# Output gathers on a kept copy of x1, a written-out first pair, and layer norms in another order

### What does this kernel compute?

```python
# layer 0
h = jnp.maximum(_layernorm(x, axis=-1), 0.0)
x = x + (jnp.einsum('nm,bmo->bno', adj, h @ weight) + bias)
# layer 1
h = jnp.maximum(_layernorm(x, axis=-1), 0.0)
def step(h, _):                       # five times
    m = jnp.einsum('nm,bmd->bnd', adj, h)
    av = jnp.concatenate([m, m], axis=-1)
    u3 = h @ u3_w.T + u3_b
    z = jax.nn.sigmoid(av @ w3_w.T + w3_b + u3)
    r = jax.nn.sigmoid(av @ w4_w.T + w4_b + u3)
    hv = jnp.tanh(av @ w5_w.T + w5_b + (r * h @ u5_w.T + u5_b))
    return (1.0 - z) * h + z * hv
x = x + h                             # h after the five steps
```

### Which lines change?

- The first pair's rounds stand outside the hardware loop, which now runs over pairs 1 to 6.
- ScalarE copies x1 into `y` (`keep_x1`) and `output` adds the turned state to that copy. `output` of slot 0 now stands at the end of the last step of slot 1, that of slot 1 at the end of the first step of the next pair; before, each stood ahead of a `layer_sum` or behind the last `rest_m` of a layer round.
- `first_h` stands ahead of `layer_sum` (slot 0) or behind `rest_m` (slot 1) instead of ahead of the product with r. The halves of `round_y1` and `rest_y1` of slot 1 alternate with the copies and sums of the first step.
- Layer 0's norm of slot 1 moves: in the prologue its statistics stand before the top factor is read and its normalisation before the weights are scaled; at borders its statistics, its rounding and its rest move to the two last steps of the pair.
- In the prologue VectorE normalises half 0 of the first layer 1 input, GpSimd half 1.

```diff
@@ -244,13 +245,17 @@
                     step(p, 1 + i, 0)
                     step(p, 1 + i, 1)
 
-            for slot in range(2):
-                layer(0, slot)
-            with eng.Fori(0, PAIRS - 1) as p:
+            def pair(p):
                 middle(p)
                 for slot in range(2):
                     step(p, END, slot)
                     layer(p + 1, slot)
+
+            for slot in range(2):
+                layer(0, slot)
+            pair(0)
+            with eng.Fori(1, PAIRS - 1) as p:
+                pair(p)
             middle(PAIRS - 1)
             for slot in range(2):
                 step(PAIRS - 1, END, slot)
@@ -375,9 +380,13 @@
                                                ).then_inc(turned[half], 16)
 
             def turn_first(p, slot):
-
                 n = n_layer(p, slot)
                 for half in range(2):
+                    if not is_start(p):
+
+                        sp.wait_ge(turned_hi[slot][half], 16 * STEPS * p)
+                        sp.wait_ge(turned_lo[slot][half], 16 * STEPS * p)
+                        sp.sem_inc(turn_asked, 1)
                     for done, source, dest, landed in (
                             (nh_hi_done, nh_hi[slot], h16_hi[slot], first_hi_in[slot]),
                             (nh_lo_done, nh_lo[slot], h16_lo[slot], first_lo_in[slot])):
@@ -387,23 +396,25 @@
                                                flat(source, half)).then_inc(landed[half], 16)
 
             def layer(p, slot):
-                if not is_start(p):
-                    turn(p - 1, END, slot, n_step(p - 1, END, slot))
                 if slot == 1:
                     turn_first(p, 0)
                     if not is_start(p):
-                        store(p - 1, 1)
+                        store(p - 1, 0)
+                if not is_start(p):
+                    turn(p - 1, END, slot, n_step(p - 1, END, slot))
 
             def step(p, t, slot):
                 if layer_before(p, t, slot) is None:
                     turn(p, t if slot == 1 else 0, 1 - slot, n_step(p, t, slot) - 1)
-                if is_end(t) and slot == 1:
+                if is_end(t) and slot == 1 and is_final(p):
                     store(p, 0)
                 if is_first(t) and not is_final(p):
                     sp.wait_ge(nh_lo_done, 2 * n_layer(p, slot) + 2)
                     load_x(p + 1, slot)
                 if is_first(t) and slot == 0:
                     turn_first(p, 1)
+                    if not is_start(p):
+                        store(p - 1, 1)
 
             all_rounds(sp, layer, step)
             store(PAIRS - 1, 1)
...
@@ -437,16 +448,16 @@
                                         b0_rows[:, :].unsqueeze(1).to_broadcast([P, BLOCKS, D]), op=ALU.add
                                         ).then_inc(x_biased, 1)
 
-            def normalise1(p, slot):
-
-                n = n_layer(p, slot)
-                pool.wait_ge(moment_op[1], MOMENT_OPS * (n + 1))
+            def normalise1(p, slot, halves=range(2)):
+
+                pool.wait_ge(moment_op[1], MOMENT_OPS * (n_layer(p, slot) + 1))
                 pool.sem_inc(moment_asked, 1)
-                for b in range(BLOCKS):
-                    last = nc.gpsimd.tensor_scalar(x_in[slot][:, b, :], x1[slot][:, b, :], rstd[slot][:, b:b + 1],
-                                                   shift[slot][:, b:b + 1], ALU.mult, ALU.add)
-                    if b % HB == HB - 1:
-                        last.then_inc(y1_ready, 1)
+                for half in halves:
+                    for b in range(half * HB, (half + 1) * HB):
+                        last = nc.gpsimd.tensor_scalar(x_in[slot][:, b, :], x1[slot][:, b, :],
+                                                       rstd[slot][:, b:b + 1], shift[slot][:, b:b + 1],
+                                                       ALU.mult, ALU.add)
+                    last.then_inc(y1_ready[half], 1)
 
             def layernorm1(p, slot):
 
@@ -482,19 +493,24 @@
                                                    ALU.mult, ALU.mult)
                 last.then_inc(w_scaled, 1)
 
-            layernorm0(0, 0)
+            for slot in range(2):
+                layernorm0(0, slot)
             scale_weights()
-            layernorm0(0, 1)
             pool.wait_ge(b0_in, 16)
             for slot in range(2):
                 bias_x(0, slot)
-            normalise1(0, 0)
-            with pool.Fori(0, PAIRS - 1) as p:
+            normalise1(0, 0, [1])
+
+            def pair(p):
                 normalise1(p, 1)
                 for slot in range(2):
                     layernorm0(p + 1, slot)
                     bias_x(p + 1, slot)
                 layernorm1(p + 1, 0)
+
+            pair(0)
+            with pool.Fori(1, PAIRS - 1) as p:
+                pair(p)
             normalise1(PAIRS - 1, 1)
 
         @block.tensor
...
@@ -718,12 +734,23 @@
                     nc.scalar.activation(flat(ny_hi[slot], half), flat(y[slot], half), ACT.Relu
                                          ).then_inc(ny_hi_done, 1)
 
+            def round_y1_half(p, slot, half):
+
+                act.wait_ge(y1_ready[half], n_layer(p, slot) + 1)
+                nc.scalar.activation(flat(nh_hi[slot], half), flat(x_in[slot], half), ACT.Relu
+                                     ).then_inc(nh_hi_done, 1)
+
             def round_y1(p, slot):
 
                 for half in range(2):
-                    act.wait_ge(y1_ready, 2 * n_layer(p, slot) + half + 1)
-                    nc.scalar.activation(flat(nh_hi[slot], half), flat(x_in[slot], half), ACT.Relu
-                                         ).then_inc(nh_hi_done, 1)
+                    round_y1_half(p, slot, half)
+
+            def keep_x1(p, slot):
+
+                act.wait_ge(x1_ready, 2 * n_layer(p, slot) + 2)
+                if not is_final(p):
+                    act.wait_ge(ny_lo_done, 2 * n_layer(p + 1, slot) + 2)
+                nc.scalar.activation(y[slot][:, :, :], x1[slot][:, :, :], ACT.Copy).then_inc(x1_kept, 1)
 
             def round_h(q, slot):
 
...
@@ -758,23 +784,24 @@
                 g = g_layer(p, slot)
                 if not is_start(p):
                     q = n_step(p - 1, END, slot)
+                    if slot == 1:
+                        round_y1(p, 0)
                     candidate(q)
                     round_m(g, 0)
                     round_h(q, slot)
                     if slot == 0:
-                        round_y0(p, 1)
-                    else:
-                        round_y1(p, 0)
-                else:
-                    if slot == 0:
-                        round_weights()
+                        keep_x1(p - 1, 0)
+                    round_m(g, 1)
+                elif slot == 0:
+                    round_weights()
                     round_m(g, 0)
-                round_m(g, 1)
-                if is_start(p) and slot == 0:
                     round_y0(0, 1)
+                    round_m(g, 1)
                     round_turned_weights()
                     act.wait_ge(bias_done, 1)
-                elif is_start(p):
+                else:
+                    round_m(g, 0)
+                    round_m(g, 1)
                     round_y1(0, 0)
 
             def step(p, t, slot):
@@ -786,11 +813,12 @@
                 round_m(g, 1)
                 if before is None:
                     act.wait_ge(r_sum, 2 * q)
-                copy_hu(q)
-                if is_first(t) and slot == 0:
-                    round_y1(p, 1)
-                if is_end(t) and slot == 0 and not is_final(p):
-                    round_y0(p + 1, 0)
+                for half in range(2):
+                    copy_hu(q, half)
+                    if is_first(t) and slot == 0:
+                        round_y1_half(p, 1, half)
+                if is_end(t) and not is_final(p):
+                    round_y0(p + 1, slot)
                 for half in range(2):
                     c = cols(half)
                     act.wait_ge(r_sum, 2 * q + half + 1)
@@ -806,6 +834,8 @@
                     last = nc.scalar.activation(z[slot][:, c], ps_u[half][:, :], ACT.Sigmoid,
                                                 bias=bias[:, BZ:BZ + 1], scale=w_inv[:, GATES:GATES + 1])
                 last.then_inc(z_ready, 1)
+                if is_end(t) and (slot == 1 or is_final(p)):
+                    keep_x1(p, slot)
 
             all_rounds(act, layer, step)
             candidate(QS * PAIRS - 1)
@@ -833,6 +863,8 @@
                 for k in range(2):
                     nc.vector.tensor_scalar(top_diag[:, k, :], ident[:, :], tops[:, k:k + 1], None, ALU.mult
                                             ).then_inc(top_op, 1)
+                dve.wait_ge(x_loaded[1], 16)
+                statistics(0, 1, range(HB))
                 dve.wait_ge(top_spread, 1)
                 nc.vector.tensor_reduce(top[:, :], ps_m[0][:, 0:2 * P].rearrange("p (k n) -> p k n", k=2),
```

(85 more changed lines are left out.)

### What did one profiled run look like?

How to read it: one execution, slowest core, us unless ns; L and a number is a source line. 1 busy time by engine, 2 the same in 40 slices (tenths; PEclk the granted TensorE clock), 3 DMA queues, 4 the chain that set the end, 5 groups by cost and what they waited for, 6 DMA issues and landing times.

```text
span 1634.8 us, 23757 instructions
## 1 busy us (share of the span) xinstructions
PE 1569.5 (96%) x7471; PEld 722.0 (44%) x7471; DVE 1102.5 (67%) x1978; ACT 781.6 (48%) x1234; POOL 367.5 (22%) x821
## 2 busy tenths in 40 slices
PE   5699999999999999999999999999999999999997
PEld 4344444444444444444444444444444444444443
DVE  6577567776677666777666766677666775666566
ACT  3155544555445544354544455345553555445554
POOL 4335003430125202061020800226002350030000
PEclk8899999999999999999999999999999999999999
DMA  3121112111122111311113111221112211121111
GB/s 145 26 52 26 39 40 65 39 39 26 39 64 46 31 32 32 79 37 32 32 32 83 26 39 26 48 67 39 26 35 68 51 26 39 39 51 27 39 26 52
DMA packets 214228, 71.74 MB, mean 44 GB/s; under 512 B 208192, under 2 KB 209088, under 8 KB 214208
## 3 DMA queue, kind: packets, MB, share of 16 engines
q1 hardware_dynamic: 212480, 70.83, 18.6%
q10 hardware_dynamic: 1728, 0.66, 0.2%
HBM read 13.24 MB, written 8.39 MB: 13 GB/s over the span
## 4 chain that ended last, share of the span: by engine, by line
PE 83%; DVE 7%; issue 3%; POOL 2%; DMA 2%; ACT 1%; SPq 1%; DVEq 0%; POOLq 0%; ACTq 0%
PE ps_m L545 52%; PE ps_v L567 4%; PE ps_v L571 4%; PE ps_v L569 4%; PE ps_u L571 4%; PE ps_u L569 4%; PE ps_u L567 4%; PE ps_r L567 2%; PE ps_r L571 2%; PE ps_r L569 2%; POOL x_in L446 2%; DMA n_lo<-h_lo 1%; SPq L374 1%; DVE stats L890 1%; DMA adj_in<-in_adj_dram 1%
## 5 line engine op out<-in xcount | busy, mean ns | idle before, releaser
L545 PE MATMUL ps_m<-adj_hi,nh_hi 128*128 128x512 f16 x1280 | 487.8, 381 | 8.3 <-DVE nh_lo L931 8.3
L545 PE MATMUL ps_m<-adj_lo,nh_hi 128*128 128x512 f16 x1280 | 487.3, 381 | 0.0
L545 PE MATMUL ps_m<-adj_hi,nh_lo 128*128 128x512 f16 x1280 | 486.7, 380 | 0.0
L737 ACT ACTIVATE m_hi<-ps_m 128x512 f16<-128x512 f32 x192 | 113.3, 590 | 349.3 <-PE ps_m L545 349.3
L937 DVE SCALAR_TENSOR_TENSOR m_lo<-ps_m,m_hi 128x512 f16<-128x512 f32 x192 | 132.0, 687 | 169.7 <-ACT m_hi L737 168.9
L946 DVE SCALAR_TENSOR_TENSOR cand<-cand,h 128x512 f32<-128x512 f32 x160 | 124.1, 795 | 151.8 <-ACT cand L748 151.8
L732 ACT ACTIVATE h_hi<-h 128x512 f16<-128x512 f32 x158 | 97.5, 632 | 245.1 <-DVE h L958 245.1
L306 POOL TENSOR_TENSOR mean<-stats 128x8 f32<-128x8 f32 x23 | 7.9, 345 | 861.3 <-DVE stats L890 861.2
L545 PEld LDWEIGHTS ps_m<-adj_hi,nh_hi 128*128 128x128 f16 x1280 | 125.8, 98 | 165.0 <-ACT nh_hi L725 10.8
L545 PEld LDWEIGHTS ps_m<-adj_hi,nh_lo 128*128 128x128 f16 x1280 | 125.7, 98 | 152.7 <-issue 3.0
L545 PEld LDWEIGHTS ps_m<-adj_lo,nh_hi 128*128 128x128 f16 x1280 | 125.8, 98 | 149.5 <-issue 3.5
(11 more groups left out here) (141 smaller groups left out, 2320.6 us busy)
## 6 DMA issues: line engine op xcount, KB each, us to landing
x_in<-in_x_dram SPq DMA_DIRECT2D x16, 512.0 KB, 3.4
out_dram<-y SPq DMA_DIRECT2D x16, 512.0 KB, 2.7
adj_in<-in_adj_dram SPq DMA_DIRECT2D x8, 512.0 KB, 7.4
nh_hi<-h_hi SPq DMA_TRANSPOSE x128, 2.4
nh_lo<-h_lo SPq DMA_TRANSPOSE x128, 2.4
h_hi<-nh_hi SPq DMA_TRANSPOSE x32, 2.4
h_lo<-nh_lo SPq DMA_TRANSPOSE x32, 2.4
n_hi<-h_hi SPq DMA_TRANSPOSE x30, 2.4
```

The costliest lines, as they stand in the source:

```text
L545: last = nc.tensor.matmul(ps_m[half][:, :], a[slot][:, k, :], b[:, k, cols(half)], start=(k == 0 and n == 0), stop=(k == BLOCKS - 1 and n ...
L737: nc.scalar.activation(m_hi[:, cols(half)], ps_m[half][:, :], ACT.Copy, scale=M_SCALE).then_inc(m_hi_done, 1)
```

### How long did it take before?

| what | value |
|---|---|
| time, median of 3 runs | 1637.52 us (1635.42 to 1637.56) |
| time of the profiled execution | 1636.72 us |
| its span | 1634.8 us |
| TensorE (PE) busy | 1569.5 us, 96% |
| VectorE (DVE) busy | 1102.5 us, 67% |
| ScalarE (ACT) busy | 781.6 us, 48% |
| GpSimd (POOL) busy | 367.5 us, 22% |
| share of TensorE in the chain that ended last | 83% |
| granted TensorE clock, mean over the span | 0.983 of full speed |
| waits of TensorE in the first 130 us: ny_lo, top_diag, first adj, nh_lo, adj_lo (two places), rh_lo | 10.7, 6.4, 6.0, 3.2, 2.8 and 1.3, 0.9 us |
| waits of TensorE at one later border (610 to 690 us) | nh_lo 0.7, rh_lo 2.7 us |

### What was expected?

TensorE, busy 96% of the span, was taken to bound the kernel, so only its idle and lost clock could go: 36 us at borders plus 17 us in the prologue, 53 us, less 3 us, giving 1587 us, 1577 to 1610 in 8 of 10.

### What happened to the run time?

New time over old: 0.9741, so faster.

The changed kernel takes 1595.05 us (median of 4 runs, 1594.48 to 1595.74) against 1637.54 us for the kernel before (4 runs): a ratio of 0.9741, 95% interval 0.9729 to 0.9754. That is 42.5 us less. The profiled execution took 1594.64 us with a span of 1592.9 us; TensorE is busy for 1553.1 us of it, 98% (before 1569.5 us, 96%), at a mean granted clock of 0.993 (before 0.983).

A forecast was written before the change was run, and what follows sets the result against it.

The forecast's parts named there:

- The main cause: Pair borders: output moved from ahead of layer_sum, nh about 2 us and rh_lo about 3 us earlier, wait nearly gone.
- the earlier first_h: Pair borders: its 1.3 us leave the place behind nh_lo and cost the same 1.3 us ahead of layer_sum.
- The wait of 0.72 us for nh_lo at each border: Pair borders: this wait, put at 0.7 us, counted in the 5.2 us a border, 36 us for seven, to be won.
- The clock around the waits: Behind each border wait: clock 0.65 for 2.2 us and 0.84 for 6 us, losing 1.7 us, to be won back.
- The prologue: Before the pairs: 10.7 us for ny_lo, 2.9 us of clock, 1.3 us for adj_lo and shorter first waits, about 17 us.
- The wait for nh there: Prologue: the first wait for nh_lo, 3.2 us, falls to about 2.
- the first wait for rh_lo: Prologue: this wait of 0.9 us goes.
- the moved outputs and the copies of x1 fall into slack: Moved outputs and two copies of about 1.2 us a pair on ScalarE, 48% busy, were claimed hidden in slack.
- 3 us taken off for remainders: Whole kernel: 3 us taken off the summed gain of 53 us for remainders.
- The slower case: Borders: ScalarE waits at round_y1 ahead of the candidate; some 3 us late, over 5 us stall and clock, about 1645 us; slower 0.04.
- Writing out the first pair: First pair: changes no engine's order inside it, counted as nothing.

### Why was the prediction right, and which term was off?

**The main cause.** The forecast was that taking the output from ahead of layer_sum, the sum into x1, at the pair borders shortens the chain into the product with rh and removes its wait. That is what happened: the wait for rh_lo, the low part of r times h, fell from 19.9 us in eight pairs to 1.0 us, and with the output of slot 1 alone put back ahead of layer_sum the kernel took 1623.65 us against 1595.05 us. The output waits 2.0 us there for the last turned half and then takes 1.9 us more, while the sum into x1 and all behind it stand in VectorE's list. Of the measured 42.5 us the larger part is this move, about 6 us the earlier first_h (1601.40 us with it late again), and about 15 us the prologue; these sum to about 51 us. A new wait took 11 us back, and the three are measured in different kernels, so they need not add up exactly. The forecast had nh about 2 us and rh_lo about 3 us sooner at a border. VectorE's rows, before and after:

```profile
681.01 1.29 DVE L1062 TENSOR_TENSOR rh_lo<-rh,rh_hi 128x512 f16<-128x512 f32 x2
```

```profile
655.77 1.33 DVE L1106 TENSOR_TENSOR rh_lo<-rh,rh_hi 128x512 f16<-128x512 f32 x2
```

The second half of the layer product of slot 1 starts at 661.26 us before and 639.20 us after. From there to the end of rh_lo it was 21.0 us and is 17.9 us, and to the end of nh_lo 17.1 and 15.1 us: 3.1 and 2.0 us less. The wait of 0.72 us for nh_lo at each border, 5 us in all, was forecast to go and went. Before the change the rounding and rest of that input stood behind the new state; no run puts them back there, so the cause of this part is read from the order and not shown.

**The clock around the waits.** The forecast counted 1.7 us of lost clock behind every border wait and expected it back. Before the change the granted clock was 0.65 for 2.2 us and 0.84 for 6 us behind such a wait, a mix of the 2.4 and 1.2 GHz levels. After the change it is 1.00 there. The forecast was right in size but counted seven borders where six lost it; behind the wait of 2.71 us at 1274.9 us the clock had not fallen:

```profile
1274.84:1277.14 2.30, 2.20 (x11) 1.02 (x12) 0.98 (x2) 2.30 (x4) 0.00 (x0) 1.00 0.00 0
```

(a window of the kernel before).

**The prologue.** It was put at 17 us, of which 10.7 us were the wait for ny_lo. The prologue part alone, put into the kernel before, brings 15.9 us. The wait for nh there fell from 3.2 to 2.6 us and not to 2, and the first wait for rh_lo stayed (0.9 and 1.0 us), where it was said to go. In the changed kernel only 14.1 us of this are left at the first product with rh: in the first pair first_h, now ahead of the sum into x1, stands idle 3.8 and 1.4 us for its transposes, and the sum comes 5.0 us later than with the prologue part alone. The forecast counted first_h at its 1.3 us of work and no idle time for its transposes.

**What was off.** The prediction said 1587 us, 8 us too fast. The failed term is "the moved outputs and the copies of x1 fall into slack", with 3 us taken off for remainders. They did not: the seven new waits of 1.57 us for m_lo, the low part that the layer 0 product of slot 1 needs, cost 11 us. The miss would have been larger without luck: 11 us of new waits, 3 us less in the prologue and 1.7 us of clock that was never lost at the seventh border make some 16 us, and against them stand the 3 us taken off and the 4 to 5 us of idle that the list of waits does not show and the forecast did not count. The reading had each engine's busy share, and not its place in line. At the border GpSimd's eight normalising instructions, which had taken 4.82 us, take 8.83 us beside a VectorE that now works without a gap, on instructions with two inputs in SBUF. ScalarE and VectorE stand at their result ahead of the candidate and the new state, so m_lo, behind both, is 1.57 us late. Two runs show the two links apart: with the rounding and rest of that input put behind the candidate the wait is gone and the kernel takes 1587.75 us, although GpSimd takes 9.26 us; with the output of slot 0 cut to 8 columns of 512 (part of the result left out) and every place kept, GpSimd takes 6.33 us, the wait is gone too, and the kernel takes 1585.81 us.

**The slower case.** It was said that ScalarE, standing at the rounding ahead of the candidate, might make all behind it late if GpSimd came no earlier. The mechanism was real: the candidate starts at 631.9 us although the gate z and the copy of x1 are done by 628.3 us, 3.6 us late. Its price was overrated: 1.57 us and no clock a border, not over 5 us. The 1645 us given for it need some 8 us a border on top of 1587 us, the 3 us of lateness and the 5 us of stall and clock together, though the lateness is what makes the stall; 5 us at each of seven borders make 1622 us.

**Writing out the first pair** was counted as nothing, and alone it gives a ratio of 1.0001 (0.9991 to 1.0011).

### What carries over to other kernels?

Put work that waits for a DMA behind the work that the bottleneck engine needs next, even where it costs a copy to free a buffer: a 2.0 us wait and 1.9 us of work ahead of the chain cost 28.6 us in seven borders. Before calling a moved piece hidden in slack, check in the timeline each engine that runs beside its new place, and what stands behind it in line; a busy share of 67% and 22% did not show that GpSimd would be held up and that two engines would then wait for it. A time lost behind a wait of the matmul engine includes its clock, but not after each wait, so it is counted as likely and not as certain. Nor does a lost clock always cost time: in the first pair of the changed kernel the clock was 0.72 for 6 us and the first product with rh started at 76.26 us; with the output of slot 1 put back, which leaves this pair as it is, the clock stayed at 1.00 and the product started at 76.18 us, since VectorE's chain was what it waited for.

### What did the runs show of the hardware?

- GpSimd's 128x128 tensor_scalar took 0.46 us in the median of the span, and up to 1.92 us at the border. The windows of the border in the kernel after, with VectorE first busy and then idle, show how the eight were spread:

```profile
622.51:629.90 7.39, 7.39 (x36) 3.31 (x35) 7.37 (x12) 5.40 (x8) 7.39 (x5) 1.00 0.00 0
629.90:631.34 1.44, 1.44 (x8) 0.68 (x7) 0.00 (x0) 0.00 (x0) 1.43 (x4) 1.00 0.45 91
```

  Five began in the first 7.4 us and three in the next 1.4 us; one lies in both windows. The Trainium skill, in "SBUF — State Buffer", section "Who interferes with whom", says that a VectorE instruction with two SBUF inputs contends with a GpSimd instruction that reads SBUF, and that the ports they share are an exclusive lock. The traces agree: the output reads y and the turned state, both in SBUF, and GpSimd's eight instructions go from 8.83 to 6.33 us when it is cut to 8 columns. The other way round, with slot 0's input rounded behind the candidate, a 128x512 subtraction on VectorE that starts 0.27 us behind a 128x1024 addition of 2.56 us on GpSimd takes 2.83 us instead of 0.69 us, in three pairs, and TensorE waits 0.92 us in each.
- The clock does not answer a wait of one length in one way. Behind waits of 2.71 us it fell at six of seven borders of the kernel before, to between 0.51 and 0.77 over the next 2.3 us, and not at the seventh; with the first pair written out alone it fell at five of the seven. Behind 2.6 us in the prologue it was 0.72 for 6 us in the changed kernel and 1.00 with the prologue part alone. What decides it no run here shows.
